# ScalarE begins the last tile of graph step two and VectorE ends it; ScalarE's fourth tile is attended ahead of VectorE's batch of three

## The chip, the cores and the metric

The kernel runs on 1 core of one Trainium2 chip. The time is the device time of one execution in microseconds (us), and of several runs the median counts. TensorE multiplies matrices, VectorE, ScalarE and GpSimd work element by element, and SyncE issues the DMAs.

## The reference, cut to what matters

The reference chains four graph layers over 2048 nodes with 512 features. The change touches the first layer only. It makes two steps (`s` = 0 and 1, called step one and step two here), each with a dense attention matrix A, whose rows keep only the largest probabilities up to a sum of 0.9:

```python
logits = Q @ W2 @ K.T                       # 2048 x 2048
probs  = softmax(sorted logits)             # per row
keep   = the first k_i with cumulated sum >= 0.9
A      = softmax(masked logits)
for s in range(2):
    A  = _adj_from_feats(Xa, W1, W2, W3)
    Xf = R @ Xf                             # R: adj with the identity added, rows normalised
    Xa = A @ Xa
    Z  = Z + (Xf @ U1s[s] + Xa @ U2s[s])
```

The second step's Q and K come from the first step's Xa, so no scores of step two can be made before all tiles of step one are attended. Layer norm, then three other graph layers and an MLP follow; nothing in them changes.

## The kernel before, in words

`graph_phase` computes the layer in tiles of 128 rows, 16 per step (`s.0` to `s.15`). A row's threshold isn't found by sorting but by bisection: 21 rounds (`BISECT_STEPS`) of "which mass lies at or above this trial value". Each step goes as follows:

- TensorE makes a tile's scores (`scores`, line 815), VectorE takes the row maximum (`max`, L568), and ScalarE takes the exponential with the row sum (`exp`, L687). The first six tiles of a step are the ramp, in which TensorE does nothing else.
- The 21 rounds per tile are shared. VectorE works in batches: tiles 1 to 4, 6 to 9, 11 to 13, and 15 alone (`BATCHES`). One `rnd` is one round for a whole batch: a row sum per tile (L591), a comparison (L593) and a choice (L597 or, for the single tile, L604). For the batches of several tiles GpSimd works out both next trial values (`hl`). ScalarE has tiles 0, 5, 10 and 14 for itself: `S` (L698) and `R` (L702 to L711) are the two halves of one of its rounds. Its last round writes `lane_floor` and raises the semaphore `floor_set`.
- `mask` (L614) on VectorE zeroes what lies below the threshold and sums the rest.
- TensorE transposes the masked tile (`tr`, L773, four groups), ScalarE copies each group out of PSUM (`pt`, L636), and TensorE multiplies (`mm`, L865, four groups). That is "attending" the tile. ScalarE scales the result into a row (`xa`, L631).
- In step one TensorE then turns the result (`turn`), makes the next step's keys and queries from it (`kq`, L875), and its products with two weights (`uy`, `ue`, L883). ScalarE copies each out (`xat`, `kqe`, `uye`, `uee`), GpSimd adds (`addy`, L532). SyncE stores and reloads keys and queries (`kqout`, `kkin`, `q`), and loads C (`cin`, L496) into the room of X when all tiles of step one are attended and added.
- In between stand 16 products of a tile with the adjacency matrix per step (`rel`, L836 and L842, copied out by `rele`), with additions on GpSimd (`addc`, `addf`). `addo` (L547) is GpSimd's addition to an attended tile of step two, stored by `oout`.

What sets the order of the work is a table written out, `ORDER`: for each of the five engines a list of items like `rnd:1.3` (what, step, tile or batch), which the engine's program works off in that order with semaphore waits between the engines. Each engine executes its list in order, so a waiting item holds all behind it. Turns of the buffers (which PSUM bank, which row) follow from the place in the lists. PSUM has two banks for transposes and two for sums, and `place` numbers the tiles in the order in which they are attended.

The last items of the graph phase are the mask and the attending of tile 1.15; `project_phase` (from L889) then reads what was stored.

Of the kernel before, what the change touches and what calls it, by code (L numbers as in the profile page):

```python
# [123 lines left out]
mm:0.15.1 tr:0.15.3 mm:0.15.2 mm:0.15.3 turn:0.15 ue:0.12 kq:0.15 uy:0.13 ue:0.13 scores:1.0 scores:1.1 scores:1.2
scores:1.3 scores:1.4 scores:1.5 uy:0.14 ue:0.14 uy:0.15 ue:0.15 rel:0.10 rel:0.11 rel:0.12 rel:0.13 rel:0.14 rel:0.15
rel:1.0 scores:1.6 rel:1.1 tr:1.0.0 tr:1.0.1 rel:1.2 scores:1.7 mm:1.0.0 tr:1.0.2 rel:1.3 scores:1.8 mm:1.0.1 tr:1.0.3
mm:1.0.2 mm:1.0.3 rel:1.4 scores:1.9 rel:1.5 tr:1.1.0 tr:1.1.1 rel:1.6 scores:1.10 mm:1.1.0 tr:1.1.2 rel:1.7 mm:1.1.1
tr:1.1.3 mm:1.1.2 mm:1.1.3 tr:1.2.0 scores:1.11 tr:1.2.1 rel:1.8 mm:1.2.0 tr:1.2.2 rel:1.9 mm:1.2.1 tr:1.2.3 mm:1.2.2
mm:1.2.3 tr:1.3.0 tr:1.3.1 mm:1.3.0 scores:1.12 tr:1.3.2 rel:1.10 mm:1.3.1 tr:1.3.3 mm:1.3.2 mm:1.3.3 tr:1.4.0 tr:1.4.1
rel:1.11 mm:1.4.0 tr:1.4.2 rel:1.12 scores:1.13 mm:1.4.1 tr:1.4.3 mm:1.4.2 mm:1.4.3 tr:1.5.0 tr:1.5.1 rel:1.13 mm:1.5.0  # L130
tr:1.5.2 rel:1.14 scores:1.14 mm:1.5.1 tr:1.5.3 mm:1.5.2 mm:1.5.3 tr:1.6.0 tr:1.6.1 rel:1.15 mm:1.6.0 tr:1.6.2 mm:1.6.1
tr:1.6.3 mm:1.6.2 mm:1.6.3 tr:1.7.0 tr:1.7.1 mm:1.7.0 tr:1.7.2 mm:1.7.1 tr:1.7.3 mm:1.7.2 mm:1.7.3 tr:1.8.0 tr:1.8.1
mm:1.8.0 tr:1.8.2 mm:1.8.1 tr:1.8.3 mm:1.8.2 mm:1.8.3 tr:1.9.0 tr:1.9.1 mm:1.9.0 scores:1.15 tr:1.9.2 mm:1.9.1 tr:1.9.3
mm:1.9.2 tr:1.10.0 mm:1.9.3 tr:1.10.1 mm:1.10.0 tr:1.10.2 mm:1.10.1 tr:1.10.3 mm:1.10.2 mm:1.10.3 tr:1.11.0 tr:1.11.1
mm:1.11.0 tr:1.11.2 mm:1.11.1 tr:1.11.3 mm:1.11.2 mm:1.11.3 tr:1.12.0 tr:1.12.1 mm:1.12.0 tr:1.12.2 mm:1.12.1 tr:1.12.3
mm:1.12.2 mm:1.12.3 tr:1.13.0 tr:1.13.1 mm:1.13.0 tr:1.13.2 mm:1.13.1 tr:1.13.3 mm:1.13.2 mm:1.13.3 tr:1.14.0 tr:1.14.1
mm:1.14.0 tr:1.14.2 mm:1.14.1 tr:1.14.3 mm:1.14.2 mm:1.14.3 tr:1.15.0 tr:1.15.1 mm:1.15.0 tr:1.15.2 mm:1.15.1 tr:1.15.3
mm:1.15.2 mm:1.15.3
# [26 lines left out]
exp:1.3 R:1.0 exp:1.4 S:1.0 exp:1.5 R:1.0 S:1.0 uye:0.14 R:1.0 uee:0.14 S:1.0 uye:0.15 R:1.0 uee:0.15 S:1.0 R:1.0 S:1.0
R:1.0 S:1.0 rele:0.10 R:1.0 S:1.0 R:1.0 S:1.0 R:1.0 rele:0.11 S:1.0 R:1.0 S:1.0 R:1.0 rele:0.12 S:1.0 R:1.0 S:1.0 R:1.0
S:1.0 rele:0.13 R:1.0 S:1.0 R:1.0 S:1.0 R:1.0 rele:0.14 S:1.0 R:1.0 S:1.0 R:1.0 S:1.0 rele:0.15 R:1.0 S:1.0 R:1.0 S:1.5
R:1.5 S:1.5 rele:1.0 R:1.5 S:1.5 exp:1.6 R:1.5 S:1.5 R:1.5 pt:1.0.0 pt:1.0.1 rele:1.1 S:1.5 R:1.5 S:1.5 R:1.5 rele:1.2 S:1.5
R:1.5 pt:1.0.2 S:1.5 exp:1.7 R:1.5 S:1.5 R:1.5 S:1.5 R:1.5 S:1.5 pt:1.0.3 R:1.5 exp:1.8 xa:1.0 rele:1.3 S:1.5 R:1.5 S:1.5
R:1.5 S:1.5 R:1.5 rele:1.4 S:1.5 R:1.5 S:1.5 R:1.5 exp:1.9 pt:1.1.0 pt:1.1.1 rele:1.5 S:1.5 R:1.5 S:1.5 R:1.5 S:1.5 rele:1.6  # L170
R:1.5 S:1.5 pt:1.1.2 R:1.5 S:1.5 exp:1.10 R:1.5 S:1.10 R:1.10 S:1.10 pt:1.1.3 R:1.10 S:1.10 pt:1.2.0 xa:1.1 rele:1.7 R:1.10
pt:1.2.1 S:1.10 R:1.10 S:1.10 exp:1.11 R:1.10 rele:1.8 S:1.10 pt:1.2.2 R:1.10 S:1.10 R:1.10 S:1.10 R:1.10 S:1.10 pt:1.2.3
R:1.10 S:1.10 R:1.10 pt:1.3.0 pt:1.3.1 xa:1.2 rele:1.9 S:1.10 R:1.10 S:1.10 pt:1.3.2 R:1.10 S:1.10 exp:1.12 R:1.10 S:1.10
R:1.10 pt:1.3.3 S:1.10 R:1.10 xa:1.3 pt:1.4.0 pt:1.4.1 rele:1.10 S:1.10 R:1.10 S:1.10 R:1.10 S:1.10 rele:1.11 R:1.10
# [1772 lines left out]
```

## Time and profile before

| What | us |
|---|---|
| Median of 3 runs | 2913.57 |
| Lowest and highest run | 2910.13, 2987.64 |
| The profiled execution | 2913.66 |
| Its span from the first to the last instruction | 2911.9 |
| Busy in the span: TensorE, VectorE | 2513.4, 2179.4 |
| Busy in the span: ScalarE, GpSimd | 1481.5, 540.3 |

The rows further down are of the profiled execution. Their times count from the start of its span. A timeline merges neighbouring instructions of one line into a row; an `[idle before <-releaser]` behind a row tells how long the engine stood still before it and which instruction ended that. TensorE's products of fp32 data are recorded as two passes each, so "x8" is four products. A window row lists the busy time of each engine in a stretch.

### The profile page before, as it was taken

What the parts mean: (1) busy time and instruction counts of PE and PEld (TensorE: products, weight loads), DVE (VectorE), ACT (ScalarE), POOL (GpSimd) and SP (SyncE); (2) the same over time, 40 slices, a digit from 0 to 9 for tenths busy, and PEclk for the clock granted to TensorE, in tenths of its full rate; (3) what the DMA queues carried; (4) which work ended last, traced back from release to release, by engine and by line L of the source; (5) the groups of instructions that cost most, each with busy time, mean ns of one, the idle gap of its engine ahead of it and who ended that gap; (6) DMA issues with size and microseconds to landing.
All of it is one profiled execution on the core that took longest, in us unless ns stands there. A gap on an engine that the chain in (4) does not pass through costs nothing. (4 is left out here: it accounts for less than half of the span.)

```text
span 2911.9 us, 22702 instructions
## 1 busy us (share of the span) xinstructions
PE 2513.4 (86%) x7832; PEld 1101.6 (38%) x7832; DVE 2179.4 (75%) x2355; ACT 1481.5 (51%) x2365; POOL 540.3 (19%) x324
## 2 busy tenths in 40 slices
...
GB/s 130 166 107 114 58 52 39 41 24 21 15 29 84 119 103 76 72 74 59 42 22 8 60 132 58 44 72 73 115 59 129 101 206 34 59 45 45 75 14 80
DMA packets 145511, 207.88 MB, mean 71 GB/s; under 512 B 13960, under 2 KB 88584, under 8 KB 139880
## 3 DMA queue, kind: packets, MB, share of 16 engines
...
## 5 line engine op out<-in xcount | busy, mean ns | idle before, releaser
L591 DVE SCALAR_TENSOR_TENSOR g_junk<-g_prob,g_next_trial 128x2048 uint8<-128x2048 f32 x462 | 1131.9, 2450 | 15.8
L698 ACT ACTIVATE g_junk_act<-g_prob,g_neg_trial 128x2048 uint8<-128x2048 f32 x168 | 336.4, 2002 | 2.8
L702 ACT ACTIVATE g_junk_act<-g_prob,g_neg_trial 128x2048 uint8<-128x2048 f32 x168 | 336.1, 2000 | 3.2
L1809 DVE SCALAR_TENSOR_TENSOR e_prob<-e_source,reach,edge 128x2048 f32<-128x2048 f32 (+1 forms) x160 | 298.6, 1919 | 42.8 <-ACT e_source L1723 14.7
L526 POOL TENSOR_SCALAR g_met_trial<-g_next_trial 128x4 f32<-128x4 f32 (+1 forms) x126 | 169.3, 1343 | 761.0 <-DVE g_next_trial L597 559.6
L865 PE MATMUL g_psum<-g_B,g_late_room 128*128 128x512 f32 x512 | 240.6, 619 | 23.0 <-ACT g_late_room L636 16.5
L1840 PE MATMUL e_acc<-e_prob,Wh 128*64 128x512 f32 x1024 | 231.5, 602 | 18.6 <-ACT Wh L1729 17.6
L865 PE MATMUL g_psum<-g_X,g_late_room 128*128 128x512 f32 x512 | 236.7, 610 | 7.7 <-ACT g_late_room L636 6.7
L527 POOL TENSOR_SCALAR g_next_trial<-g_next_trial 128x4 f32<-128x4 f32 (+1 forms) x126 | 238.1, 1890 | 9.0
L842 PE MATMUL g_psum<-g_X,g_adj_T 128*128 128x512 f32 x512 | 229.5, 606 | 11.6 <-DMA g_adj_T<-in_adj_t_dram 11.6
L1205 PE MATMUL t_psO<-V,t_PT 128*128 128x512 f32 x512 | 229.3, 596 | 4.7 <-ACT t_PT L1154 4.7
L842 PE MATMUL g_psum<-g_B,g_adj_T 128*128 128x512 f32 x512 | 223.8, 595 | 2.6 <-DMA g_adj_T<-in_adj_t_dram 2.6
L1190 PE MATMUL t_psL<-kT,qT 128*128 128x512 f32 x512 | 222.5, 592 | 3.4 <-DVE t_score L1109 2.4
L1154 ACT COPY t_PT<-t_psT 128x512 f32<-128x512 f32 x64 | 35.9, 587 | 306.8 <-PE t_psT L1179 306.8
L1109 DVE SCALAR_TENSOR_TENSOR t_score<-t_psL,t_adj_rows 128x2048 f32<-128x2048 f32 x16 | 36.7, 2292 | 202.0 <-PE t_psL L1190 193.8
L773 PE MATMUL g_psum<-ident,g_prob 128*128 128x128 f32 x512 | 76.7, 284 | 109.0 <-DVE g_prob L614 105.2
L636 ACT COPY g_late_room<-g_psum 128x512 f32<-128x512 f32 x136 | 76.8, 586 | 180.1 <-PE g_psum L773 178.5
L842 PEld LDWEIGHTS g_psum<-g_X,g_adj_T 128*128 128x128 f32 x512 | 99.0, 194 | 140.2 <-issue 123.4
L865 PEld LDWEIGHTS g_psum<-g_B,g_late_room 128*128 128x128 f32 x512 | 98.0, 199 | 138.8 <-issue 111.5
L568 DVE TENSOR_REDUCE g_neg_max<-g_psum 128x1 f32<-128x2048 f32 x32 | 73.1, 2291 | 97.0 <-PE g_psum L815 96.2
L842 PEld LDWEIGHTS g_psum<-g_B,g_adj_T 128*128 128x128 f32 x512 | 97.8, 191 | 126.5 <-issue 123.1
L1190 PEld LDWEIGHTS t_psL<-kT,qT 128*128 128x128 f32 x512 | 97.1, 190 | 126.6 <-issue 123.3
...
## 6 DMA issues: line engine op xcount, KB each, us to landing
g_adj_T<-in_adj_t_dram SPq DMA_DIRECT2D x256, 128.0 KB, 2.4
...
```

What stands on the lines that cost most here:

```text
L526: nc.gpsimd.tensor_scalar(met_trial[:, k % 2, 0:w], next_trial[:, k % 2, 0:w], hi, None, ALU.mult).then_inc(choices_set, 1)
L527: nc.gpsimd.tensor_scalar(next_trial[:, (k + 1) % 2, 0:w], next_trial[:, k % 2, 0:w], lo, None, ALU.mult)\
L591: chain(nc.vector.scalar_tensor_tensor(out=junk[:, :], in0=row, scalar=at[:, m:m + 1], in1=row, op0=ALU.is_ge, op1=ALU.mult, accum_out=mas ...
L636: nc.scalar.copy(dst, psT[turn % 2] if len(dst.shape) == 2 else psT[turn % 2].rearrange("p (k i) -> p k i", k=KT)).then_inc(t_emptied, 1)
L698: chain(nc.scalar.activation(junk_act[:, :], row, ACT.Sign, bias=neg_trial[:, :], accum_out=balance[:, :]))
L702: chain(nc.scalar.activation(junk_act[:, :], row, ACT.Relu, bias=neg_trial[:, :], accum_out=excess[:, :]))
L842: mm = nc.tensor.matmul(bank, adj_T[:, m % RING, jj, :], rows[:, j, :], start=False, stop=(j == NT - 1))
L865: mm = nc.tensor.matmul(bank, PT[:, m % 2, jj * P:(jj + 1) * P], rows[:, j, :], start=(j == 0), stop=(j == NT - 1))
L1190: mm = nc.tensor.matmul(psL[:, c * 512:(c + 1) * 512], qT[:, k, i * P:(i + 1) * P], kT[:, k, c * 512:(c + 1) * 512], start=(k == 0), stop= ...
L1205: mm = nc.tensor.matmul(psO[:, :], PT[:, nPT % 4, n * P:(n + 1) * P], V[:, m, :], start=(m == 0), stop=(m == NT - 1))
L1809: nc.vector.scalar_tensor_tensor(out=tile_of(q, j, e), in0=source[:, p % 2, e, lo:hi], scalar=reach[:, j, h:h + 1], in1=edge[:, j, lo:hi], ...
L1840: mm = nc.tensor.matmul(acc[use % RING][e * HID:(e + 1) * HID, :], Wh[:, 2 * p + e, j, :], tile_of(q, j, e)[:, c * C:(c + 1) * C], start=( ...
```

## The change

Three things change.

1. ScalarE makes the first 7 rounds of tile 1.15 (seven pairs `S:1.15 R:1.15`), directly behind its last round of tile 1.14. VectorE makes the remaining 14 instead of 21. `lane_rounds` counts ScalarE's rounds of a tile; a tile with 21 takes its threshold from ScalarE's `lane_floor`, and for tile 1.15 VectorE's batch begins at round `begun` = 7, from the floor that ScalarE's last trial value gives.
2. Tile 14 is attended ahead of tiles 11 to 13 in both steps, and its turn, keys and products with weights move with it in step one. Of the products with weights (`uy`, `ue`) one stands behind the six ramp scores of step two instead of four.
3. The rest of the five tables is ordered anew around that. Step one's rows up to that end are as before. On SyncE the ten loads of C go ahead of the queries of tiles 1.3 to 1.7. In step two the relation items of TensorE stand elsewhere by a place or two (`rel:1.15` ahead of `tr:1.6.0`), and ScalarE's first round of tile 1.14 comes directly behind `exp:1.14`.

```diff
@@ the tables, the end of step two
 "DVE":
-rnd:1.2 rnd:1.2 rnd:1.2 rnd:1.2 max:1.15 rnd:1.2 rnd:1.2 rnd:1.2 rnd:1.2 rnd:1.2 rnd:1.2 rnd:1.2 rnd:1.2 rnd:1.2 mask:1.14
+rnd:1.2 rnd:1.2 rnd:1.2 rnd:1.2 max:1.15 rnd:1.2 rnd:1.2 rnd:1.2 rnd:1.2 rnd:1.2 rnd:1.2 rnd:1.2 rnd:1.2 mask:1.14 rnd:1.2
...
-rnd:1.3 rnd:1.3 rnd:1.3 rnd:1.3 rnd:1.3 rnd:1.3 rnd:1.3 rnd:1.3 rnd:1.3 rnd:1.3 rnd:1.3 rnd:1.3 mask:1.15
+rnd:1.3 rnd:1.3 rnd:1.3 rnd:1.3 rnd:1.3 mask:1.15
 "ACT":
+R:1.14 S:1.14 R:1.14 S:1.14 R:1.14 S:1.14 R:1.14 S:1.14 R:1.14 S:1.15 R:1.15 S:1.15 R:1.15 pt:1.14.0 pt:1.14.1 S:1.15 R:1.15
+pt:1.14.2 S:1.15 pt:1.14.3 R:1.15 S:1.15 R:1.15 xa:1.14 S:1.15 R:1.15 pt:1.11.0 pt:1.11.1 S:1.15 R:1.15 pt:1.11.2 pt:1.11.3
@@ graph_phase
-        lane_turn = {}
+        lane_turn, lane_rounds = {}, {}
         for what, s, i, *_ in listed("ACT"):
             if what == "R":
                 lane_turn.setdefault((s, i), len(lane_turn))
+                lane_rounds[s, i] = lane_rounds.get((s, i), 0) + 1
@@ VectorE
-                    tiles, k = BATCHES[i], steps.get((s, i), 0)
+                    tiles = BATCHES[i]
+                    begun = lane_rounds.get((s, tiles[0]), 0)
+                    k = steps.get((s, i), begun)
...
-                    if k == 0:
+                    if k == begun:
...
+                        elif begun:
+                            dve.wait_ge(floor_set, lane_turn[s, tiles[0]] + 1)
+                            chain(nc.vector.tensor_scalar(floor[:, 0:w], lane_floor[:, first:first + w], -(1 - 5e-7) / up[begun], None,
+                                                          ALU.mult))
...
-                    if (s, i) in lane_turn:
+                    if lane_rounds.get((s, i)) == BISECT_STEPS:
@@ ScalarE
-                    if k + 1 < BISECT_STEPS:
+                    if k + 1 < lane_rounds[s, i]:
```

How the instructions stand at three places follows.

ScalarE, the end of step two, before: behind the last round of tile 1.14 (`g_lane_floor`) stand the transpose copies (L636) and result copies (L631) of the tiles 11 to 15.

```order
L706 ACTIVATE g_factor<-g_reached,g_middle,g_spread 128x1
L711 ACTIVATE g_lane_floor<-g_neg_trial,g_factor 128x1
L636 COPY g_late_room<-g_psum 128x512 x4
L631 ACTIVATE g_late_room<-g_psum,g_inv_kept 128x512
L636 COPY g_late_room<-g_psum 128x512 x4
```

The same place after the change (the lines are seven further down there, L718 is L711 and L643 is L636):

```order
L718 ACTIVATE g_lane_floor<-g_neg_trial,g_factor 128x1
L703 ACTIVATE g_neg_trial<-g_total 128x1
L704 ACTIVATE g_goal<-g_total 128x1
L705 ACTIVATE g_junk_act,g_balance<-g_prob,g_neg_trial 128x2048
L709 ACTIVATE g_junk_act,g_excess<-g_prob,g_neg_trial 128x2048
L710 ACTIVATE g_above<-g_balance,g_n_column 128x1
L711 ACTIVATE g_lack<-g_above,g_goal,g_neg_trial 128x1
L712 ACTIVATE g_reached<-g_lack,g_excess 128x1
L713 ACTIVATE g_factor<-g_reached,g_middle,g_spread 128x1
L716 ACTIVATE g_neg_trial<-g_neg_trial,g_factor 128x1
```

Tile 1.15's rounds have moved in behind the floor of tile 1.14, two of them ahead of the first transpose copy.

VectorE, the start of the last batch, before (the masks of tiles 11 to 13 end there, then the goal, the floor and the first trial value of tile 1.15 are made from the row sum):

```order
L614 SCALAR_TENSOR_TENSOR g_prob,g_kept<-g_prob,g_next_trial 128x2048
L617 RECIPROCAL g_inv_kept<-g_kept 128x1
L577 TENSOR_SCALAR g_goal<-g_total 128x1
L585 TENSOR_SCALAR g_floor<-g_total 128x1
L587 TENSOR_SCALAR g_trial<-g_floor 128x1
L591 SCALAR_TENSOR_TENSOR g_junk,g_mass<-g_prob,g_trial 128x2048
```

and after:

```order
L621 SCALAR_TENSOR_TENSOR g_prob,g_kept<-g_prob,g_next_trial 128x2048
L624 RECIPROCAL g_inv_kept<-g_kept 128x1
L580 TENSOR_SCALAR g_goal<-g_total 128x1
L589 TENSOR_SCALAR g_floor<-g_lane_floor 128x1
L594 TENSOR_SCALAR g_trial<-g_floor 128x1
L598 SCALAR_TENSOR_TENSOR g_junk,g_mass<-g_prob,g_trial 128x2048
```

The floor now comes from ScalarE's `g_lane_floor`, with a wait.

SyncE, the start of step two, before (`g_q_tile` are the queries of a tile, two loads each, `g_X<-c` the loads of C):

```order
L452 DMA e<-g_late_room 128x512
L440 DMA g_q_tile<-q 64x128 x12
L448 DMA y<-g_late_room 128x512
L452 DMA e<-g_late_room 128x512
L496 DMA g_X<-c 128x512 x10
```

and after:

```order
L453 DMA e<-g_late_room 128x512
L441 DMA g_q_tile<-q 64x128 x2
L497 DMA g_X<-c 128x512 x10
L449 DMA y<-g_late_room 128x512
L441 DMA g_q_tile<-q 64x128 x10
```

The ten loads of C and a store of `y` have moved ahead of five of the six query tiles.

## Rows read from the trace of the kernel before

**Rows 1.** Busy time by stretch: us, instructions (x), granted clock, DMA share, GB/s

```profile
899.00:1500.00 601.00, 547.46 (x1386) 244.47 (x1387) 589.33 (x572) 511.72 (x795) 257.01 (x146) 0.96 0.26 77
1500.00:1565.00 65.00, 1.35 (x4) 0.28 (x2) 63.56 (x68) 32.78 (x53) 31.19 (x16) 0.55 0.03 8
```

**Rows 2.** Timeline, VectorE: start us, us, line, operation, out<-in, [idle before <-releaser]

```profile
744.01 0.16 DVE L617 RECIPROCAL g_inv_kept<-g_kept 128x1 f32<-128x1 f32 x1
...
822.61 2.35 DVE L591 SCALAR_TENSOR_TENSOR g_junk<-g_prob,g_trial 128x2048 uint8<-128x2048 f32 x1
...
825.64 2.35 DVE L591 SCALAR_TENSOR_TENSOR g_junk<-g_prob,g_trial 128x2048 uint8<-128x2048 f32 x1
...
833.91 0.16 DVE L617 RECIPROCAL g_inv_kept<-g_kept 128x1 f32<-128x1 f32 x1
...
1570.93 0.15 DVE L587 TENSOR_SCALAR g_trial<-g_floor 128x1 f32<-128x1 f32 x1
...
1638.39 2.35 DVE L614 SCALAR_TENSOR_TENSOR g_prob<-g_prob,g_floor 128x2048 f32<-128x2048 f32 x1
```

**Rows 3.** Timeline, TensorE, end of step two

```profile
1565.61 1.97 PE L773 MATMUL g_psum<-ident,g_prob 128*128 128x128 f32 x8 [64.26 <-DVE g_prob L614]
...
1625.82 7.03 PE L865 MATMUL g_psum<-g_B,g_late_room 128*128 128x512 f32 x16
...
1640.80 1.97 PE L773 MATMUL g_psum<-ident,g_prob 128*128 128x128 f32 x8 [7.95 <-DVE g_prob L614]
```

**Rows 4.** Timeline, TensorE, end of step one

```profile
761.64 1.97 PE L773 MATMUL g_psum<-ident,g_prob 128*128 128x128 f32 x8 [26.50 <-DVE g_prob L614]
...
779.30 1.04 PE L773 MATMUL g_psum<-ident,g_prob 128*128 128x128 f32 x8
...
785.68 0.60 PE L773 MATMUL g_psum<-ident,g_prob 128*128 128x128 f32 x4
...
806.24 0.60 PE L773 MATMUL g_psum<-ident,g_prob 128*128 128x128 f32 x4
...
864.50 7.11 PE L883 MATMUL g_psum<-g_U,g_prob 128*128 128x512 f32 x16
...
871.54 3.70 PE L815 MATMUL g_psum<-g_KK,g_q_tile 64*128 64x512 f32 x16
```

**Rows 5.** Timeline, GpSimd and VectorE, first rounds of step two

```profile
909.24 3.18 POOL L532 TENSOR_TENSOR g_late_room<-g_late_room,g_X 128x512 f32<-128x512 f32 x1 [5.44 <-ACT g_late_room L631]
...
911.34 3.23 DVE L591 SCALAR_TENSOR_TENSOR g_junk<-g_prob,g_next_trial 128x2048 uint8<-128x2048 f32 x1
```

**Rows 6.** Timeline, ScalarE, its fourth tile of step two

```profile
1383.20 0.68 ACT L631 ACTIVATE g_late_room<-g_psum,g_inv_kept 128x512 f32<-128x512 f32 x1
...
1384.74 0.58 ACT L636 COPY g_late_room<-g_psum 128x512 f32<-128x512 f32 x1 [0.28 <-PE g_psum L773]
...
1385.22 0.21 ACT L696 ACTIVATE g_neg_trial<-g_total 128x1 f32<-128x1 f32 x1
...
1392.25 2.00 ACT L698 ACTIVATE g_junk_act<-g_prob,g_neg_trial 128x2048 uint8<-128x2048 f32 x1
...
1398.32 2.00 ACT L698 ACTIVATE g_junk_act<-g_prob,g_neg_trial 128x2048 uint8<-128x2048 f32 x1
...
1407.62 0.69 ACT L631 ACTIVATE g_c_row<-g_psum,g_inv_degree 128x512 f32<-128x512 f32 x1 [3.26 <-PE g_psum L842]
...
1533.80 0.29 ACT L711 ACTIVATE g_lane_floor<-g_neg_trial,g_factor 128x1 f32<-128x1 f32 x1
```

**Rows 7.** Timeline, VectorE and ScalarE, ramp of step two

```profile
884.78 2.29 DVE L568 TENSOR_REDUCE g_neg_max<-g_psum 128x1 f32<-128x2048 f32 x1 [0.89 <-PE g_psum L815]
...
890.57 1.97 ACT L687 ACTIVATE g_prob<-g_psum,g_neg_max 128x2048 f32<-128x2048 f32 x1
```

**Rows 8.** Issues of the ten loads of C, and the time to landing (tile X)

```profile
L496 SPq DMA_DIRECT2D g_X<-c x10: 319/430/466, 918.3 to 922.5; - x10
...
DMA to landing us min/median/max: 2.7/4.6/6.7
```

More of the change, by code:

```diff
@@ L124 @@
[L124 to L138, printed above, removed]
+uy:0.10 ue:0.10 tr:0.14.0 tr:0.14.1 mm:0.14.0 tr:0.14.2 mm:0.14.1 tr:0.14.3 mm:0.14.2 mm:0.14.3 tr:0.11.0 turn:0.14
```

132 lines of the change are left out of this document (72 added, 60 removed).

## Prediction

> **What bounds the kernel now.** I read the page first: the profiled execution took 2913.66 us, 0.1 us from the median of the runs (2913.57), around a span of 2911.9 us. So the sums below are made on this execution and carried over to the median as they stand. The busy shares of the whole span (TensorE 86%, VectorE 75%) say little, since several phases with different limits are in them. The change lies in the graph phase, which ends near 1661 us. The busy time by stretch of time is the view that decides [rows 1]: from 899 to 1500 us VectorE works 589.3 of 601 us and from 1500 to 1565 us 63.6 of 65 us, while TensorE has 1.35 us of work in the latter and ScalarE half of it. What VectorE lacks to the full stretch are the small gaps between its dependent instructions. Step two is therefore VectorE's chain of bisection rounds, and only what takes work from that chain, or moves its start, changes its time. At the end, VectorE's last mask at 1638.39 us releases TensorE's transposes of tile 15 at 1640.80 us after 7.95 us idle [rows 2, 3]. What follows that mask is TensorE's tile 15, one addition and one store. In step one it is otherwise: TensorE idles 26.50 us until 761.64 us, waiting for tile 11's mask, then works with hardly a gap until the first scores of step two at 871.54 us [rows 4]. The mask of tile 15 is done at 834.1 us [rows 2], with TensorE still at tile 14. There TensorE's backlog is the end.
>
> **Term 1: seven rounds leave VectorE.** In the last batch a round (trial, sum over the row, comparison, choice) comes every 3.03 us (822.61 to 825.64 in [rows 2]). The 21 rounds of step two took 1638.39 - 1570.93 = 67.46 us, and 21 x 3.03 is 63.6; the 3.8 us over it fall to the four additions that GpSimd makes in that stretch, 0.96 us each. The same lengthening is seen singly: a row sum of 2.35 us takes 3.23 us where a GpSimd addition runs into it [rows 5]. Now 14 rounds are left: 42.4 us. Three additions fall in them (tiles 11 to 13, since tile 14's comes before): 2.9 us.
>
> **Term 2: the new wait.** VectorE can't begin before ScalarE's seventh round has written its floor. Nothing but that batch is queued behind the waiting instruction on VectorE, and TensorE's tile 15 behind that. ScalarE needs 6.07 us for a round (1392.25 to 1398.32), and its tile 14 ends at 1534.1 us now [rows 6]; from 1500 to 1565 us it works half the time, all of it before that [rows 1], so five of seven rounds fit into idle time. Where does tile 14 end afterwards? Its first round moves up behind its exponential, ahead of three copies that took 1383.20 to 1385.22: 2.0 us. And a wait of 3.26 us on TensorE in that lane may go, since TensorE now relates tile 15 before it transposes tile 6, with some us of smaller ones. So the lane ends 0 to 6.5 us earlier; I take 4.0, hence 1530.1. To this come 0.5 us for the starting trial and goal, 7 x 6.07 = 42.5 us, and seven copies that the table puts between the rounds (four transposes and the result of tile 14, two transposes of tile 11), at 0.5 us each (1384.74 to 1385.22), 3.5 us. The floor is there at 1576.6 us. VectorE stands ready at 1570.9 [rows 2], so it waits 5.7 us (3.2 to 9.7 by the bounds, and more if ScalarE waits somewhere between its rounds). Then 0.2 + 42.4 + 2.9 us: the last mask starts at 1622.1 instead of 1638.4. **Gain 16.3 us**, bounds 12.3 and 18.8.
>
> Is TensorE ready by then? Its tiles 11 to 14 ran from 1565.61 to 1632.85, 16.8 us each [rows 3]. Tile 14 now goes into the idle stretch, since its mask stands one round earlier than at present. Tile 11's copies wait for ScalarE's sixth and seventh rounds, the last of them at 1576.6, so its last products come near 1583, and tiles 12 and 13 end near 1617. Term 1 is kept with some 7 us to spare, as now with 7.95. After that idle time the first transposes take 1.97 us, where 1.04 is usual [rows 3, 4]; this slow start comes before and after, so it is no term.
>
> **Term 3: the end of step one.** The 26.5 us idle stretch now holds tile 14, whose mask is done at 744.1 us already, in the same place of VectorE's order [rows 2]. The prices, all [rows 4]: a tile that starts from idle 17.7 us (761.64 to 779.30); the period of a tile with a turn, keys and one product with a weight 20.6 us (785.68 to 806.24); one such product 3.5 us (two in 864.50 to 871.54). Before, five tiles, five turns and keys and six products filled the 109.9 us from 761.64 to 871.54: 17.7 + 4 x 20.6 + 2 x 3.5 = 107.1, which leaves 2.8 us for the last turn, keys and waits. After: 744.1 + 17.7 + 3 x 20.6 + 3.5 + 2.8 = 829.9 us before tile 15. The mask of tile 15 is done at 834.1, and one more GpSimd addition now falls beside its rounds: 835.0. So the end changes hands: the mask sets it, and much of what the filled idle time gives is lost to a wait of 5 us. Behind the mask stand tile 15 with its turn, keys and one product (20.6), four more products (14.0) and a us of waiting: 35.6 us, scores at 870.6 instead of 871.5. (Before, four products stood after the six scores of the ramp, now one.) **Gain 1.0 us**; if the idle time brings the slow start it is -1, and if the products hide in waits of the transposes it is 3.
>
> **Term 4: two additions leave the rounds.** Two additions (tiles 14 and 15) ran inside step two's first rounds (the first in [rows 5]); now one is in step one and the other beside the ramp, where VectorE has time. **Gain 1.9 us**, bounds 0 and 2. TensorE's three products less after the ramp are worth nothing: VectorE paces what follows.
>
> **What the queue does.** The ten loads of C (256 KB each) move ahead of the query tiles 3 to 7 of the ramp. They wait for the sum of tile 15, which is ready 2.5 us after the first scores start. They were issued from 918.3 to 922.9 and landed 2.7 to 6.7 us after issue [rows 8]. Query tile 3 (32 KB) is thus issued 8.1 us after the first scores, lands no later than 2.7 us on if nothing holds it, and is used at 11.2, two us ahead of its maximum at 884.78. That maximum ended at 887.07 and the exponential on it began at 890.57 [rows 7], so 3.5 us of slack lie behind. I charge nothing.
>
> The ten loads, 2.6 MB, took some 11 us from first issue to last landing [rows 8]. The Trainium skill (DMA: Bandwidth & Descriptors, Queues, rings and completion order) says that each DMA engine takes descriptors in ring order; by that rule the small load stands behind all ten and lands some 6.7 us after issue, 14.8 after the first scores, 0.1 us beyond the slack, and the sum would be 0.1 us worse. Without the rule nothing changes. No row of before shows a small load behind these.
>
> **Sum.** 16.3 + 1.0 + 1.9 = 19.2 us. 2913.7 - 19.2 = 2894.5 us. All that follows the graph phase is unchanged and shifts.
>
> **The rivals.**
> A, the forecast, 0.68: 2894.5 us; its own bounds give gains of 10.3 (12.3 - 2 + 0) to 23.8 (18.8 + 3 + 2), 2890 to 2903.
> B, the handover is late, 0.17: ScalarE waits between its rounds, for TensorE's transposes of tile 14 or 11, and each such wait lands on VectorE one to one. A wait of 3.26 us stands in the lane of tile 14 [rows 6]; against it, the copies stand a round or two behind what they need. With VectorE waiting 15 us instead of 5.7 the gain is 9.9: 2904 us.
> C, both parts pay in full, 0.05: seven rounds are 21.2 us and tile 14 filling the idle of step one takes 17.7 us from TensorE's backlog, together 38.9: 2874.8 us. Against it stand the mask at 834 us, and 5.7 us of ScalarE's work that isn't there yet.
> D, slower, 0.06: the loads of C hold the ramp. Place: scores of tile 3 of step two. From 14.7 us after the first scores every us of its query tile's delay is a us of the kernel; with gains of 19.2 us the kernel is slower than before once it lands beyond 34 us. If the 2.6 MB moved at 71 GB/s, the mean over the whole span, they would take 37 us from 4.6 on, 42 in all: 27 us lost, less 19.2 gained, 2921.5 us. For it: the order puts them ahead without need. Against it: the same loads went four times faster [rows 8].
> What is left, 0.04, is spread by small waits of other rows of the tables that moved.
>
> **How the numbers follow.** The likeliest is A, 2894.5 us. The range 2886 to 2913 holds A and B, and leaves out C and D and a little of the rest. A measurement of this kernel can tell about 2% (58 us) from no change; none of the cases goes beyond it, so within 2% has 0.95, faster 0.02 for what I have missed, slower 0.03 for D being worse than worked out.
>
> **What would show it.** In the profile after: one wait of VectorE on ScalarE's floor near 1568 to 1575 of 3 to 10 us; the last mask 14 rounds and about 45 us behind it; TensorE idle 5 to 12 us before tile 15 in step two. In step one the idle of 26.5 us gone, a new one of about 5 us ahead of tile 15's transposes, and the first scores within 3 us of 871.5. If VectorE doesn't wait for the floor, term 2 was too dear; if scores of tile 3 wait for a DMA for over 4 us, D has begun; if TensorE doesn't idle ahead of tile 15 in step two, its backlog has become the end there.

## The result, and the profile after

| | before | after |
|---|---|---|
| Median of 17 runs each, us | 2912.17 | 2906.03 |
| Lowest run | 2903.6 | 2896.11 |
| Profiled execution (span) | 2913.66 (2911.9) | 2902.49 (2900.7) |

The ratio is 0.9976, with a 95% interval from 0.9967 to 0.9986: within 2%, and some 7 us faster (4 to 10). Forecast were 2894.5 us and a gain of 19.2. The direction and the range (2886 to 2913) held; the size did not, since well over half of the forecast gain is missing. Two runs before (2987.64 and 6842.6 us) and one after (4532.95 us) were disturbed, and the comparison leaves them out.

To see where it is missing, the graph phase is cut at the points where VectorE or TensorE begins something that both kernels have. VectorE, timeline of the kernel before, where four of its batches begin (0.3, 1.0, 1.2 and the last, 1.3):

```profile
766.78 0.15 DVE L585 TENSOR_SCALAR g_floor<-g_total 128x1 f32<-128x1 f32 x1
...
898.55 0.17 DVE L577 TENSOR_SCALAR g_goal<-g_total 128x4 f32<-128x4 f32 x1 [1.52 <-ACT g_prob L687]
...
1390.95 0.15 DVE L577 TENSOR_SCALAR g_goal<-g_total 128x3 f32<-128x3 f32 x1
...
1570.58 0.13 DVE L577 TENSOR_SCALAR g_goal<-g_total 128x1 f32<-128x1 f32 x1
```

The same points of the kernel after (L580 was L577 before, L621 was L614, L822 was L815), with the last batch, its new wait, and the last mask; VectorE, except for the first scores of step two on TensorE (L822):

```profile
764.67 0.15 DVE L592 TENSOR_SCALAR g_floor<-g_total 128x1 f32<-128x1 f32 x1
...
869.50 3.70 PE L822 MATMUL g_psum<-g_KK,g_q_tile 64*128 64x512 f32 x16
...
898.53 0.17 DVE L580 TENSOR_SCALAR g_goal<-g_total 128x4 f32<-128x4 f32 x1 [1.53 <-ACT g_prob L694]
...
1389.22 0.15 DVE L580 TENSOR_SCALAR g_goal<-g_total 128x3 f32<-128x3 f32 x1
...
1571.23 0.13 DVE L580 TENSOR_SCALAR g_goal<-g_total 128x1 f32<-128x1 f32 x1
1582.87 0.15 DVE L589 TENSOR_SCALAR g_floor<-g_lane_floor 128x1 f32<-128x1 f32 x1 [11.51 <-ACT g_lane_floor L718]
...
1628.27 2.35 DVE L621 SCALAR_TENSOR_TENSOR g_prob<-g_prob,g_floor 128x2048 f32<-128x2048 f32 x1
```

Differences of neighbouring starts give the stretches below (the first from `g_floor<-g_total`, 766.78 and 764.67; the last from 1570.58 and 1571.23 to the last mask, which before is at 1638.39 [rows 2]). The cut at 1390.95 and 1389.22 is the end of batch 1.1. The gains are rounded from the unrounded times.

| Stretch | before | after | gain | forecast |
|---|---|---|---|---|
| Batch 0.3 to first scores of step two | 104.8 | 104.8 | -0.1 | 1.0 |
| Ramp: first scores to batch 1.0 | 27.0 | 29.0 | -2.0 | 0 |
| Batches 1.0 and 1.1 | 492.4 | 490.7 | 1.7 | 1.9 |
| Batch 1.2 with its masks | 179.6 | 182.0 | -2.4 | 0 |
| Last batch, wait included | 67.8 | 57.0 | 10.8 | 16.3 |
| Sum | 871.6 | 863.6 | 8.0 | 19.2 |

The sum of 8.0 is close to the 7 us of the ratio. The profiled executions lie 11.2 us apart. 2.1 of that was there at 766.78 already, where VectorE's list is still the same; the kernels of the experiments that have the same tables up to there reach this place anywhere between 763.6 and 766.8 us, so it is scatter. 1.1 comes after the last mask, and 1.0 of it in the attending of tile 15: over its first 6 us TensorE had a granted clock of 0.71 after (1630.7 to 1636.7) and 0.54 before (1640.8 to 1646.8). Whether the change did that isn't shown.

TensorE at the end of step one and of step two, after: the 26.50 us of idle time [rows 4] have gone to tile 14; 4.24 us stand ahead of tile 15 in step one, and 5.41 instead of 7.95 [rows 3] in step two.

```profile
741.92 1.97 PE L780 MATMUL g_psum<-ident,g_prob 128*128 128x128 f32 x8 [10.23 <-DVE g_prob L621]
...
832.78 1.97 PE L780 MATMUL g_psum<-ident,g_prob 128*128 128x128 f32 x8 [4.24 <-DVE g_prob L621]
...
1630.69 1.97 PE L780 MATMUL g_psum<-ident,g_prob 128*128 128x128 f32 x8 [5.41 <-DVE g_prob L621]
```

**The long wait.** Once the floor is there the rest goes as forecast: 1582.87 to 1628.27 is 45.4 us, 14 rounds and three additions. But VectorE waits 11.51 us, not 5.7. ScalarE's lanes, after (timeline; `g_lane_floor` is the last instruction of a lane, first of tile 1.14, then of 1.15): tile 1.14 ends at 1534.95, where 1530.1 was forecast and 1533.80 stood before [rows 6]. The line between the two is the one wait between ScalarE's rounds of tile 1.15, 0.95 us for a transpose of tile 1.14.

```profile
1534.95 0.29 ACT L718 ACTIVATE g_lane_floor<-g_neg_trial,g_factor 128x1 f32<-128x1 f32 x1
...
1558.56 0.59 ACT L643 COPY g_late_room<-g_psum 128x512 f32<-128x512 f32 x1 [0.95 <-PE g_psum L780]
...
1582.47 0.30 ACT L718 ACTIVATE g_lane_floor<-g_neg_trial,g_factor 128x1 f32<-128x1 f32 x1
```

What held the lane of tile 1.14 stands at 1390 to 1406 us, on four engines. Timeline of the kernel after, by time:

```profile
1389.65 0.24 POOL L527 TENSOR_SCALAR g_met_trial<-g_next_trial 128x3 f32<-128x3 f32 x1 [19.83 <-DVE g_next_trial L584]
...
1392.16 3.34 POOL L548 TENSOR_TENSOR g_late_room<-g_late_room,g_row_in 128x512 f32<-128x512 f32 x1
...
1395.53 0.33 SPq L482 DMA_DIRECT2D g_row_in<-y  x1
1395.90 0.43 SPq L420 DMA_DIRECT2D g_adj_T<-in_adj_t_dram  x1
...
1398.54 5.47 PE L849 MATMUL g_psum<-g_X,g_adj_T 128*128 128x512 f32 x8 [14.35 <-DMA g_adj_T<-in_adj_t_dram]
1403.84 1.04 PE L780 MATMUL g_psum<-ident,g_prob 128*128 128x128 f32 x8
1404.56 1.07 ACT L643 COPY g_late_room<-g_psum 128x512 f32<-128x512 f32 x2 [8.22 <-PE g_psum L780]
```

Read it from below. ScalarE stands idle for 8.22 us ahead of a copy of tile 1.6's transposes. TensorE makes those at 1403.84, behind the product of tile 15 with the adjacency matrix, which has waited 14.35 us for a piece of the matrix. SyncE issued that piece at 1395.90 only, since the item ahead of it in its list refills the room (`g_row_in`) that GpSimd's addition of tile 1.5 reads until 1395.50. And that addition, whose data had long been there, stood in GpSimd's list behind `hl:1.2`, which waits for VectorE's batch 1.2 to begin at 1389.22. TensorE's wait on this load is no new one, but before, the first transposes of tile 1.6 stood ahead of it. Timeline of TensorE before:

```profile
1400.36 7.14 PE L842 MATMUL g_psum<-g_X,g_adj_T 128*128 128x512 f32 x12 [4.63 <-DMA g_adj_T<-in_adj_t_dram]
```

ScalarE then stood 3.26 us ahead of the copy of that product [rows 6].

The delay reaches VectorE ahead of the handover too. VectorE's maximum of tile 1.15 waits for TensorE's scores, which come late behind the tiles that ScalarE was late with. Before, it started without idle time:

```profile
1472.96 2.29 DVE L568 TENSOR_REDUCE g_neg_max<-g_psum 128x1 f32<-128x2048 f32 x1
```

Timeline, after:

```profile
1471.84 1.99 PE L822 MATMUL g_psum<-g_KK,g_q_tile 64*128 64x512 f32 x8
1473.97 2.29 DVE L569 TENSOR_REDUCE g_neg_max<-g_psum 128x1 f32<-128x2048 f32 x1 [2.28 <-PE g_psum L822]
```

That is nearly all of the 2.4 us of batch 1.2.

**The ramp.** TensorE and VectorE, after. The ten loads of C went out at 872.76, the queries of tile 1.3 behind them at 878.68, and the scores of that tile wait until 884.34:

```profile
876.00 3.36 PE L822 MATMUL g_psum<-g_KK,g_q_tile 64*128 64x512 f32 x8 [2.79 <-ACT g_prob L694]
...
884.34 6.56 PE L822 MATMUL g_psum<-g_KK,g_q_tile 64*128 64x512 f32 x16 [4.98 <-DMA g_q_tile<-q]
888.17 2.29 DVE L569 TENSOR_REDUCE g_neg_max<-g_psum 128x1 f32<-128x2048 f32 x1 [6.45 <-PE g_psum L822]
```

SyncE's queue, after:

```profile
872.76 5.01 SPq L497 DMA_DIRECT2D g_X<-c  x10
...
878.68 2.41 SPq L441 DMA_DIRECT2D g_q_tile<-q  x4
```

Tile 1.3's scores thus start 14.8 us after the first ones (884.34 - 869.50). The Trainium skill (DMA: Bandwidth & Descriptors, Queues, rings and completion order) has each DMA engine take descriptors in ring order, and the prediction's estimate by that rule was a landing at 14.8. The trace agrees with the rule: the DMA share was 0.85 from 878.7 to 884.3 and 0.00 from 884.3 on, so the small load came only as the transfers came to an end. That the figure fits to a tenth is luck, since the load was issued 9.2 us after the first scores instead of 8.1 and was there 5.7 us after its issue instead of 6.7. It was wanted at 11.2, as the prediction said, so it came 3.6 us late, about the slack of 3.5 us [rows 7]. By that alone next to nothing would be lost. The rest is TensorE's clock. Windows of both kernels over the scores of tile 1.3 (stretch, its length, busy time of PE, PEld, DVE, ACT, POOL, granted clock, DMA share, GB/s); before:

```profile
882.70:885.00 2.30, 1.99 (x8) 0.69 (x8) 1.41 (x2) 2.24 (x3) 0.00 (x0) 1.00 0.10 29
```

after:

```profile
884.30:888.00 3.70, 3.66 (x10) 1.75 (x12) 0.00 (x0) 3.67 (x4) 0.00 (x0) 0.50 0.00 0
```

After 4.98 us of standing still TensorE had the lower of its two clock levels (0.50 is 1.2 GHz): ten matmul records in 3.66 us, where eight took 1.99. From the start of the tile's scores to its maximum it was 3.83 us (884.34 to 888.17) instead of 2.06 (882.72 to 884.78). It had been at 0.57 in the scores before that wait already (876.0 to 879.3), behind 2.79 us of idle time. The maximum of the tile starts 18.7 us after the first scores (888.17) instead of 13.2 (884.78 in [rows 7] less 871.54): 5.4 late, and less 3.5 of slack that makes 1.9 of the 2.0 us in the table.

### The profile page after: what moved, and what is told of

The parts are those of the page before. It is cut to its first block and busy times, and to the rows that moved or that the text cites. A ratio compares the mean times of both kernels' runs of the same rounds, so it can differ in the third digit from the quotient of the medians.

```text
span 2900.7 us, 22735 instructions
## 1 busy us (share of the span) xinstructions
PE 2512.7 (87%) x7832; PEld 1101.0 (38%) x7832; DVE 2156.5 (74%) x2320; ACT 1524.6 (53%) x2430; POOL 573.7 (20%) x324
## 5 line engine op out<-in xcount | busy, mean ns | idle before, releaser
L709 ACT ACTIVATE g_junk_act<-g_prob,g_neg_trial 128x2048 uint8<-128x2048 f32 x175 | 350.4, 2002 | 3.5
L705 ACT ACTIVATE g_junk_act<-g_prob,g_neg_trial 128x2048 uint8<-128x2048 f32 x175 | 350.6, 2004 | 3.0
L527 POOL TENSOR_SCALAR g_met_trial<-g_next_trial 128x4 f32<-128x4 f32 (+1 forms) x126 | 206.6, 1640 | 727.3 <-DVE g_next_trial L604 524.3
L1816 DVE SCALAR_TENSOR_TENSOR e_prob<-e_source,reach,edge 128x2048 f32<-128x2048 f32 (+1 forms) x160 | 298.6, 1921 | 42.4 <-PE e_acc L1847 14.4
L528 POOL TENSOR_SCALAR g_next_trial<-g_next_trial 128x4 f32<-128x4 f32 (+1 forms) x126 | 228.9, 1817 | 9.0
L1116 DVE SCALAR_TENSOR_TENSOR t_score<-t_psL,t_adj_rows 128x2048 f32<-128x2048 f32 x16 | 36.7, 2292 | 203.9 <-PE t_psL L1197 194.0
L569 DVE TENSOR_REDUCE g_neg_max<-g_psum 128x1 f32<-128x2048 f32 x32 | 73.2, 2292 | 99.5 <-PE g_psum L822 98.8
L643 ACT COPY g_late_room<-g_psum 128x512 f32<-128x512 f32 x136 | 76.8, 587 | 131.4 <-PE g_psum L780 129.7
L872 PEld LDWEIGHTS g_psum<-g_X,g_late_room 128*128 128x128 f32 x512 | 96.4, 196 | 122.3 <-issue 108.8
```

The lines of the kernel that those rows point to most:

```text
L527: nc.gpsimd.tensor_scalar(met_trial[:, k % 2, 0:w], next_trial[:, k % 2, 0:w], hi, None, ALU.mult).then_inc(choices_set, 1)
L528: nc.gpsimd.tensor_scalar(next_trial[:, (k + 1) % 2, 0:w], next_trial[:, k % 2, 0:w], lo, None, ALU.mult)\
L705: chain(nc.scalar.activation(junk_act[:, :], row, ACT.Sign, bias=neg_trial[:, :], accum_out=balance[:, :]))
L709: chain(nc.scalar.activation(junk_act[:, :], row, ACT.Relu, bias=neg_trial[:, :], accum_out=excess[:, :]))
L872: mm = nc.tensor.matmul(bank, PT[:, m % 2, jj * P:(jj + 1) * P], rows[:, j, :], start=(j == 0), stop=(j == NT - 1))
L1816: nc.vector.scalar_tensor_tensor(out=tile_of(q, j, e), in0=source[:, p % 2, e, lo:hi], scalar=reach[:, j, h:h + 1], in1=edge[:, j, lo:hi], ...
```

## The experiments

The theory after the result: 8.0 = 19.2 less four losses. (a) GpSimd's order delays SyncE, TensorE and ScalarE and so the handover; (b) batch 1.2 is 2 us longer by the same cause; (c) the loads of C hold the ramp; (d) the mask sets the end of step one. The rivals: seven rounds are too many whatever the order; the new order is worth nothing or all of it; the missing microseconds are scatter. Each kernel was timed against the kernel before on the same chip. In the diffs a list is cut to the items that move.

**1. GpSimd's two additions ahead of the item that waits.**

```diff
 "POOL": 
- ... hl:1.1 hl:1.1 hl:1.1 hl:1.2 addo:1.5 addf:1.13 hl:1.2 ...
+ ... hl:1.1 hl:1.1 hl:1.1 addo:1.5 addf:1.13 hl:1.2 hl:1.2 ...
```

> The changed kernel, with GpSimd's additions addo:1.5 and addf:1.13 ahead of its first item hl:1.2. Theory: GpSimd, in order, holds them until VectorE's batch 1.2 begins; SyncE's inf:1.15 waits for them and holds the adjacency loads behind it; TensorE's rel:1.15 waits 14.35 us for a load, and ScalarE 8.22 us for the transposes of tile 1.6 behind it. Then both waits go (under 2 us each), ScalarE's floor of tile 1.15 comes some 8 us earlier, the 13.64 us round of batch 1.2 falls back to about 10.7, VectorE's wait of 11.5 us for the floor goes to 3 to 9 us, and the kernel gains 7 to 10 us over the changed one (2896 to 2899, ratio to before 0.994 to 0.9955). Rival: TensorE is late by its own work, since the 15 us of rel:1.15 now stand ahead of tile 1.6; then ScalarE's wait stays above 5 us and the time stays within 2 us of the changed kernel.

Measured: 2897.54 us against 2912.68, ratio 0.9953 (0.9938 to 0.9967). ScalarE and VectorE, timeline:

```profile
1406.16 0.59 ACT L643 COPY g_late_room<-g_psum 128x512 f32<-128x512 f32 x1 [1.74 <-PE g_psum L780]
...
1570.43 0.13 DVE L580 TENSOR_SCALAR g_goal<-g_total 128x1 f32<-128x1 f32 x1
1578.10 0.15 DVE L589 TENSOR_SCALAR g_floor<-g_lane_floor 128x1 f32<-128x1 f32 x1 [7.53 <-ACT g_lane_floor L718]
```

ScalarE's wait of 8.22 is 1.74, TensorE's for the matrix is gone, and VectorE waits 7.53 instead of 11.51. VectorE's maximum of tile 1.15 has no idle time ahead of it. Batch 1.2 takes 178.6 us instead of 182.0; of these 3.4 us, 1.4 reappear in the stretch ahead of it, into whose rounds the additions have moved. So (a) cost 4.0 us and (b) 2.0, by one pair of items in one list. The ratios say 6.7 us between the two kernels (0.0023 of 2912), a little under the 7 to 10 expected, and their intervals just touch.

**2. The queries ahead of the loads of C.**

```diff
 "SP": 
- ... q:1.2 cin:1.0 ... cin:1.9 yout:0.15 q:1.3 q:1.4 q:1.5 q:1.6 q:1.7 adj:0.10.5 ...
+ ... q:1.2 q:1.3 q:1.4 q:1.5 q:1.6 q:1.7 cin:1.0 ... cin:1.9 yout:0.15 adj:0.10.5 ...
```

> The changed kernel, with the queries of tiles 1.3 to 1.7 ahead of the ten loads of C on SyncE, as before the change. Theory: the loads of C made the scores of tile 1.3 wait 4.98 us, which ate the 2.0 us by which the first scores came earlier; then that wait goes, the rounds of batch 1.0 begin 2.0 us earlier after the first scores (27.0 instead of 29.0), and the kernel gains 2 us at most. Rival: the wait is hidden behind ScalarE's order in the ramp, and nothing changes between first scores and first round (29.0).

Measured: 2900.2 us, ratio 0.9965 (0.9953 to 0.9977). TensorE and VectorE, timeline:

```profile
871.42 3.70 PE L822 MATMUL g_psum<-g_KK,g_q_tile 64*128 64x512 f32 x16
...
882.61 3.22 PE L822 MATMUL g_psum<-g_KK,g_q_tile 64*128 64x512 f32 x8 [2.70 <-ACT g_prob L694]
...
898.45 0.17 DVE L580 TENSOR_SCALAR g_goal<-g_total 128x4 f32<-128x4 f32 x1 [1.09 <-ACT g_prob L694]
```

The wait for the DMA is gone and the ramp is 27.0 us, as before the change. The scores of tile 1.3 start at 11.2 us, and their 3.22 us at a granted clock of 0.60 (882.6 to 885.8) lie within the slack. The waits further on are as in after (11.48 us for the floor). The ratios say 3.2 us, over the 2 at most that was expected, but the interval overlaps that of after, so the 2.0 us is the profile's figure, not one of the timing.

**3. and 4. Each half alone.** First all of the new order, with the 21 rounds of tile 1.15 back on VectorE:

```diff
 "ACT": 
- ... S:1.15 R:1.15 S:1.15 R:1.15 pt:1.14.0 pt:1.14.1 S:1.15 R:1.15 pt:1.14.2 S:1.15 pt:1.14.3 R:1.15 ...
+ ... pt:1.14.0 pt:1.14.1 pt:1.14.2 pt:1.14.3 ...
 "DVE": 
- ... mask:1.13 rnd:1.3 (14 times) mask:1.15
+ ... mask:1.13 rnd:1.3 (21 times) mask:1.15
```

> The changed kernel with 0 instead of 7 rounds of tile 1.15 on ScalarE and 21 on VectorE: the new order alone. Theory: the order alone brings nothing: the first scores of step two 0 to 1 us earlier by the mask of tile 0.15, lost in the ramp, 3 us lost in batch 1.2; the last mask starts 67 us after the last batch begins; ratio to before 0.999 to 1.002. Rival: the order does the work (TensorE's idle time in both steps is filled), then it keeps half or more of the changed kernel's gain, ratio 0.998 or less.

Measured: 2915.88 us, ratio 1.0012 (1.0003 to 1.0022): the order alone makes the kernel slower by some 3 us (1 to 6). Its gains go to TensorE, which then stands idle ahead of tile 15; its losses, the load behind those of C and the late scores of tile 1.15 (3.12 us of waiting), go to VectorE. The first scores came 1.6 us later (106.6 in the table below), not 0 to 1 earlier as expected:

```profile
889.02 3.46 PE L821 MATMUL g_psum<-g_KK,g_q_tile 64*128 64x512 f32 x8 [7.32 <-DMA g_q_tile<-q]
...
1478.93 2.29 DVE L568 TENSOR_REDUCE g_neg_max<-g_psum 128x1 f32<-128x2048 f32 x1 [3.12 <-PE g_psum L821]
...
1646.40 1.97 PE L779 MATMUL g_psum<-ident,g_prob 128*128 128x128 f32 x8 [23.11 <-DVE g_prob L620]
```

Then the tables of the kernel before, with seven rounds of tile 1.15 on ScalarE behind tile 1.14 and 14 on VectorE:

```diff
 "ACT": 
- ... R:1.14 S:1.14 R:1.14 pt:1.11.0 pt:1.11.1 ...
+ ... R:1.14 S:1.14 R:1.14 S:1.15 R:1.15 (7 times) pt:1.11.0 pt:1.11.1 ...
```

> The tables of before, with seven rounds of tile 1.15 put in one piece behind ScalarE's tile 1.14 and 14 rounds on VectorE: the split alone, tiles in the old order. Theory: ScalarE has the floor at 1577, VectorE waits 6 us and its last mask starts 15 us earlier, near 1623, but TensorE then has four tiles to attend from 1577 on, 66 us, and ends tile 1.14 near 1643: the end of the phase comes 2 us earlier to 3 us later than before (ratio 0.999 to 1.001), with no idle time of TensorE ahead of tile 1.15. Rival: the mask sets the end, and the split alone gives the 10 to 15 us (ratio 0.995 to 0.997).

Measured: 2914.34 us, ratio 1.001 (1.0001 to 1.0019): no gain either, and hardly told from no change. TensorE, timeline:

```profile
1580.27 2.08 PE L872 MATMUL g_psum<-g_B,g_late_room 128*128 128x512 f32 x2 [10.54 <-ACT g_late_room L643]
...
1645.64 1.04 PE L780 MATMUL g_psum<-ident,g_prob 128*128 128x128 f32 x8
```

VectorE's last mask came at 1624.29, 14 us earlier than before, but tile 15's transposes at 1645.64, later than before (1640.80) and with no idle time: now TensorE is late with tiles 11 to 14, because ScalarE copies nothing for it while it works its seven rounds. The split in one piece makes VectorE early and the new order makes TensorE early; here neither alone moved the end forward. Two reservations belong to this. The seven rounds in one piece are what starves TensorE in kernel 4; the split in the old order with the copies between the rounds, as the change has them, was not run, so that the new order is needed isn't shown. And kernel 4 lost 2.9 us in batch 1.2 (182.6 against 179.6), with the tables of before at that place, by the same chain as the kernel after. GpSimd, SyncE and TensorE of kernel 4, timeline:

```profile
1390.61 2.40 POOL L527 TENSOR_SCALAR g_met_trial<-g_next_trial 128x3 f32<-128x3 f32 x1 [20.02 <-DVE g_next_trial L584]
...
1399.22 0.43 SPq L420 DMA_DIRECT2D g_adj_T<-in_adj_t_dram  x1
...
1401.92 7.86 PE L849 MATMUL g_psum<-g_X,g_adj_T 128*128 128x512 f32 x12 [6.87 <-DMA g_adj_T<-in_adj_t_dram]
```

The first instruction of `hl:1.2` took 2.40 us instead of 0.24 before (1391.39), the load behind it was issued 9.05 us after the start of batch 1.2 (1390.17) instead of 6.68 (1397.63 - 1390.95), and ScalarE waited 6.31 us for the product instead of 3.26. The 3.05 us more arrive at VectorE's maximum of tile 1.15 as 2.97 us of idle time. Why one GpSimd instruction takes 0.24 or 2.40 us there is open.

**5. Five rounds on ScalarE, 16 on VectorE,** otherwise the kernel after:

```diff
 "ACT": 
- ... xa:1.14 S:1.15 R:1.15 pt:1.11.0 pt:1.11.1 S:1.15 R:1.15 pt:1.11.2 pt:1.11.3 ...
+ ... xa:1.14 pt:1.11.0 pt:1.11.1 pt:1.11.2 pt:1.11.3 ...
```

> The changed kernel with 5 rounds of tile 1.15 on ScalarE and 16 on VectorE, nothing else changed. Theory: seven rounds are two too many there; VectorE waits 11.5 us for a floor that each round of ScalarE makes 6 to 7 us later, while it would make one in 3.0 us itself. With five the floor is there at about 1569, before VectorE is ready at 1571: no wait, the last mask starts 51 to 52 us behind the start of the batch instead of 57.0, and the kernel gains 5 us over the changed one (ratio to before 0.995 to 0.9965). Rival: fewer rounds on ScalarE can't help, since VectorE bounds step two and gets two rounds more (6 us): no gain or a loss, ratio 0.9975 or more.

Measured: 2902.05 us against 2913.6, ratio 0.9963 (0.9949 to 0.9977), an interval that overlaps that of after. VectorE, timeline:

```profile
1574.73 0.13 DVE L579 TENSOR_SCALAR g_goal<-g_total 128x1 f32<-128x1 f32 x1
1574.89 0.15 DVE L588 TENSOR_SCALAR g_floor<-g_lane_floor 128x1 f32<-128x1 f32 x1
```

No wait is left, and the last batch takes 51.9 us (to 1626.60) instead of 57.0, though VectorE does two rounds more. In the profile a wait of 11.5 us was dearer than two rounds at 3.03; the timing alone doesn't tell the two kernels apart.

**6. and 7. Both repairs,** the edits of 1 and 2 together, with seven rounds and with six:

> Both table edits together, the additions ahead of hl:1.2 and the queries ahead of C, with seven rounds. Theory: the two losses are separate, one in the ramp and one in batch 1.2, so the gains add: 2 us over the additions alone, 2894 to 2897 (ratio 0.9935 to 0.995); VectorE still waits 7 to 8 us for the floor. Rival: what the ramp gives comes back as a longer wait for the floor, since ScalarE's lane doesn't start earlier; then the time is that of the additions alone (0.9953).

Measured: 2894.12 us, ratio 0.9937 (0.9923 to 0.9951). VectorE waits 6.61 us:

```profile
1575.22 0.15 DVE L589 TENSOR_SCALAR g_floor<-g_lane_floor 128x1 f32<-128x1 f32 x1 [6.61 <-ACT g_lane_floor L718]
```

> The same with six rounds on ScalarE and 15 on VectorE. Theory: the floor comes 7 us earlier (one round, and two copies stand behind it no more), VectorE waits under 1.5 us, its batch has one round of 3.0 us more: the last mask 3 to 5 us earlier than with seven, the kernel 2890 to 2893 (ratio 0.992 to 0.994). Rival: TensorE, which idles only 5.4 us ahead of tile 1.15, becomes the end; then it idles 0 there and the gain is 1 us at most.

Measured: 2888.75 us, ratio 0.9919 (0.9905 to 0.9933), a hair better than expected. The interval overlaps that of seven rounds, but the last batch is 4.5 us shorter in the profile (47.7 instead of 52.1). No wait for the floor, and TensorE is nearly even with VectorE ahead of tile 15:

```profile
1618.22 1.10 PE L779 MATMUL g_psum<-ident,g_prob 128*128 128x128 f32 x8 [0.93 <-DVE g_prob L620]
```

So with the two waits out of the way the kernel of seven rounds comes close to the forecast's ratio (2894.5 / 2913.7 is 0.9934). That they agree so well is partly luck: the stretches of its profile add up to a gain of 15.4 us, not 19.2, as the end of step one loses 1.4 and VectorE still waits 6.6.

**8. Step one split as well:** the kernel of 7, and two rounds of tile 0.15 on ScalarE in the stretch in which it stood idle, 19 on VectorE.

```diff
 "ACT": 
- ... uye:0.10 uee:0.10 pt:0.14.0 pt:0.14.1 pt:0.14.2 pt:0.14.3 ...
+ ... uye:0.10 uee:0.10 S:0.15 R:0.15 pt:0.14.0 pt:0.14.1 S:0.15 pt:0.14.2 R:0.15 pt:0.14.3 ...
 "DVE": 
- ... mask:0.13 rnd:0.3 (21 times) mask:0.15
+ ... mask:0.13 rnd:0.3 (19 times) mask:0.15
```

> The same again, with step one split too: two rounds of tile 0.15 on ScalarE behind its tile 0.14, 19 on VectorE. Theory: the mask of tile 0.15 sets the end of step one (TensorE idles 3.5 to 4.5 us ahead of it), so the mask comes 6 us earlier, TensorE's idle time there goes, and the first scores come 100 to 102 us behind the start of batch 0.3 instead of 105 to 106.5; the kernel gains 3 to 5 us more (ratio 0.990 to 0.9925). Rival: TensorE's own backlog or the store and reload of the keys sets that end, and nothing moves (first scores at 105 us).

Measured: 2882.41 us, ratio 0.989 (0.9875 to 0.9905), the fastest of all. VectorE and TensorE, timeline:

```profile
763.68 0.15 DVE L589 TENSOR_SCALAR g_floor<-g_lane_floor 128x1 f32<-128x1 f32 x1
...
827.15 1.04 PE L780 MATMUL g_psum<-ident,g_prob 128*128 128x128 f32 x8
...
862.49 3.70 PE L822 MATMUL g_psum<-g_KK,g_q_tile 64*128 64x512 f32 x16
```

The kernel it was made from, 7, has the mask's wait there:

```profile
831.71 1.97 PE L779 MATMUL g_psum<-ident,g_prob 128*128 128x128 f32 x8 [4.27 <-DVE g_prob L620]
```

With two rounds fewer tile 15's transposes come without idle time, and the first scores 98.8 us after the start of the batch instead of 106.4 in kernel 7 (763.63 to 870.08). Of these 7.6 us, 4.6 are the earlier start of tile 15 (two rounds are 6.1 us, but TensorE was still busy when the mask was done), and 3.0 come behind it: from the transposes to the first scores TensorE needs 35.3 us instead of 38.4, at a granted clock of 1.00 instead of 0.50 over the first 6 us. So the mask did set the end of step one, and its wait cost more than its length. The gain over 7 is larger than the 3 to 5 us expected, as the clock's part wasn't foreseen.

The stretches of all kernels side by side, each from its own profiled execution, cut as above (here the first stretch starts at `g_goal`, 0.2 us earlier):

| Kernel | 0.3 to scores | ramp | 1.0, 1.1 | 1.2 | last batch | ratio |
|---|---|---|---|---|---|---|
| before | 104.9 | 27.0 | 492.4 | 179.6 | 67.8 | 1 |
| after | 105.0 | 29.0 | 490.7 | 182.0 | 57.0 | 0.9976 |
| 1, additions first | 105.1 | 29.0 | 492.1 | 178.6 | 53.1 | 0.9953 |
| 2, queries first | 106.4 | 27.0 | 490.3 | 182.3 | 57.0 | 0.9965 |
| 3, order only | 106.6 | 29.7 | 490.4 | 183.8 | 66.9 | 1.0012 |
| 4, split only | 105.2 | 27.0 | 492.4 | 182.6 | 51.6 | 1.001 |
| 5, five rounds | 106.5 | 29.4 | 490.4 | 183.0 | 51.9 | 0.9963 |
| 6, repaired, seven | 106.3 | 27.0 | 492.1 | 178.8 | 52.1 | 0.9937 |
| 7, repaired, six | 106.6 | 27.0 | 492.3 | 178.8 | 47.7 | 0.9919 |
| 8, step one too | 99.0 | 27.0 | 492.1 | 178.6 | 47.5 | 0.989 |

## Why the prediction was half right

**Term 1, the rounds that leave VectorE: right.** 14 rounds and three additions took 45.4 us, where 0.2 + 42.4 + 2.9 = 45.5 was worked out.

**Term 2, the new wait: the step that failed.** The mechanism, VectorE waiting for ScalarE's floor and nothing else behind it, was right, the size was not: 11.5 us instead of 5.7, and beyond the bound of 9.7. The sentence at fault is "a wait of 3.26 us on TensorE in that lane may go, since TensorE now relates tile 15 before it transposes tile 6". I asked what the move does for the copy that waited, and not what the moved product itself waits for. It waits for a DMA, and with the transposes now queued behind it ScalarE inherited that wait: 3.26 became 8.22. Without it the lane does end as assumed: in kernel 1 138.4 us after the start of batch 1.2 (1530.20 - 1391.84), in the sum 139.2 (1530.1 - 1390.95), in after 145.7. Even then VectorE waits 7.5 us. Two things make up what is over 5.7: ScalarE needs 47.5 us from one floor to the other (1530.20 to 1577.70) and not 46.5, as it waits 1.01 us for a transpose of tile 14 (0.95 in after, 1558.56 above); and VectorE, without the loss in batch 1.2, is ready 1 us sooner than before (178.6 instead of 179.6). Rival B named that wait for tile 14, ScalarE waiting between its rounds, and it came, at 1 us and not at 9. That its 2904 us lies nearest to the 2906.03 is luck: the large wait was at tile 6, 150 us before.

**Batch 1.2: a loss of 2.4 us that no term had.** The sum took VectorE's 1570.9 over from before, as if nothing ahead could move it. The maximum of tile 1.15 had been released just in time before, and any delay of TensorE there lands on it. Kernels 1, 6, 7 and 8, without the delay, don't have the loss (178.6 to 178.8 us); kernels 2, 3 and 5, with it, have it (182.3 to 183.8). Kernel 4 has it too, in the order of before, as its load also stood behind `hl:1.2` and came later than in the profile of before.

**Term 3, the end of step one: forecast 1.0, measured -0.1 in after,** -0.2 in kernel 1, and -1.4 to -1.7 in the five other kernels with the same tables there (106.3 to 106.6 against 104.9). That the mask would become the end was right, as kernel 8 shows. The lower bound of -1, given for a slow start of TensorE after idle time, was the better guess; the last section shows that start. (In adding up its lowest gain the prediction took -2 for this term, where its own bound was -1: 11.3 instead of 10.3. Nothing hangs on it.)

**Term 4, two additions fewer: right,** 1.7 us of 1.9.

**The queue: charged nothing, cost 2.0 us.** The slack of 3.5 us and the time at which the load is wanted, 11.2, were right. Wrong was to let the load land 2.7 us after its issue "if nothing holds it" into the sum, with ten loads just ahead of it in the same queue; and that a TensorE that has waited comes back at the lower clock was in neither price. The sentence beside the sum, on the ring order, had the landing (by two errors that cancel, as said above) and the loss at 0.1. Rival D, the loads of C holding the ramp, happened in small, not at its price of 27 us.

Together: 5.5 (term 2) + 2.4 (batch 1.2) + 2.0 (ramp) + 1.1 (term 3) + 0.2 (term 4) = 11.2 us, the distance between 19.2 and 8.0. (The 5.8 us by which the wait was too long show as 5.5, as the sum let VectorE be ready at 1570.9, 0.35 us behind the instruction from which the table counts.) By the signs that the prediction named, the wait for the floor was out of its 3 to 10 us, and the scores of tile 3, which waited 4.98 us for a DMA, were over the 4 us for rival D's beginning.
